# Row maxima transposed in the score banks, two sequences masked by TensorE, and other orders in the first bodies

**Profiler page.** One profiled execution on the slowest core, in us unless ns is written; L12 is line 12 of the kernel. 1 busy time (PEld: TensorE's weight loads), 2 busy tenths in 40 slices (PEclk: granted clock), 3 DMA queues, 4 the chain that ended last, 5 costly groups with the idle time before them and its releaser, 6 DMA issues.

```text
span 1463.6 us, 34292 instructions
## 1 busy us (share of the span) xinstructions
PE 1384.1 (95%) x13316; PEld 1179.3 (81%) x13316; DVE 1106.3 (76%) x2574; ACT 931.8 (64%) x1857; POOL 1024.1 (70%) x561
## 2 busy tenths in 40 slices
PE   3679999999999999999999999999999999999886
PEld 2457788888888888888888888888888888887775
DVE  3577777878887787788777878887787888877641
ACT  1235766666677666667766666777666667766652
POOL 5167777777876777788677777877777778777750
PEclk7679999999999999999999999999999999999998
DMA  7964445665544566645446665544566655445000
GB/s 99 154 63 56 61 57 72 80 80 63 61 67 65 66 80 80 72 55 70 64 63 78 80 80 55 68 67 66 66 80 80 78 52 70 65 56 63 21 20 15
DMA packets 106752, 98.32 MB, mean 67 GB/s; under 512 B 10496, under 2 KB 85216, under 8 KB 106336
## 3 DMA queue, kind: packets, MB, share of 16 engines
q1 hardware_dynamic: 106592, 96.15, 52.0%
HBM read 28.72 MB, written 8.40 MB: 25 GB/s over the span
## 4 chain that ended last, share of the span: by engine, by line
PE 86%; DMA 5%; DVE 4%; SPq 1%; POOL 1%; issue 1%; ACT 1%; DVEq 0%; ACTq 0%; POOLq 0%
PE bank L599 15%; PE bank L611 13%; PE o_bank L558 9%; PE bank L438 7%; PE bank L525 4%; DMA stack<-mTl 4%; PE bank L460 4%; PE bank L654 4%; PE bank L664 4%; PE bank L532 4%; PE bank L488 4%; PE bank L580 3%; PE bank L566 3%; PE bank L500 3%; PE bank L464 2%; PE bank L528 2%
## 5 line engine op out<-in xcount | busy, mean ns | idle before, releaser
L1201 POOL TENSOR_TENSOR pf<-pf 128x2560 f16<-128x2560 f32 x128 | 570.5, 4457 | 6.1 <-ACT pf L802 0.6
L802 ACT ACTIVATE pf<-bank 128x512 f32<-128x512 f32 (+1 forms) x640 | 349.8, 593 | 89.5 <-PE bank L532 43.1
L1006 DVE TENSOR_REDUCE mx<-bank 128x2 f32<-128x512 f32 (+3 forms) x576 | 363.2, 650 | 19.6 <-PE bank L500 15.9
L1195 POOL TENSOR_SCALAR_AFFINE_SELECT pf<-pf 128x1024 f32<-128x1024 f32 x128 | 140.0, 1094 | 296.7 <-ACT pf L802 296.7
L599 PE MATMUL bank<-nT,wfc 128*128 128x256 f32 x1024 | 248.3, 385 | 1.1 <-DVE o_sb L1087 1.1
L611 PE MATMUL bank<-wm,hid 128*128 128x256 f32 x1024 | 245.4, 383 | 0.0
L987 DVE TENSOR_TENSOR bank<-bank,causal 128x256 f32<-128x256 f32 (+1 forms) x384 | 193.0, 518 | 65.5 <-PE bank L488 63.4
L611 PEld LDWEIGHTS bank<-wm,hid 128*128 128x128 f32 x1024 | 187.1, 190 | 25.9
L599 PEld LDWEIGHTS bank<-nT,wfc 128*128 128x128 f32 x1024 | 184.3, 190 | 21.5 <-issue 1.4
L836 ACT ACTIVATE hid<-bank,bfc 128x256 f32<-128x256 f32 x256 | 105.9, 467 | 102.1 <-PE bank L599 101.7
L558 PE MATMUL o_bank<-vp,pf 128*128 128x49 bf16 (+1 forms) x5120 | 164.0, 185 | 1.8 <-POOL pf L1201 1.8
(11 more groups left out here) (98 smaller groups left out, 2270.1 us busy)
## 6 DMA issues: line engine op xcount, KB each, us to landing
stack<-qk_p SPq DMA_DIRECT2D x128, 166.5 KB, 7.3
stack<-qk_p SPq DMA_DIRECT2D x64, 294.5 KB, 5.1
stack<-qk_p SPq DMA_DIRECT2D x128, 128.0 KB, 6.1
xcs<-in_xc_chan SPq DMA_DIRECT2D x32, 333.0 KB, 2.9
xt<-in_x_tok SPq DMA_DIRECT2D x32, 256.0 KB, 3.8
out<-o_sb SPq DMA_DIRECT2D x32, 256.0 KB, 4.0
ct<-in_ctx_tok SPq DMA_DIRECT2D x32, 77.0 KB
cTt<-in_ctx_chan SPq DMA_DIRECT2D x32, 77.0 KB
```

The costliest lines, as they stand in the source:

```text
L802: nc.scalar.activation(dst, src, ACT.Exp, scale=HD ** -0.5).then_inc(t_done, 1)
L1006: v.tensor_reduce(dst, src, AX_X, ALU.max, negate=True).then_inc(s_done, 1)
L1201: g.tensor_tensor(low(pf[q][:, :]), pf[q][:, :], high(pf[q][:, :]), ALU.subtract).then_inc(pl_ready, 1)
```

**Old kernel.**

- time, median of 3: 1466.98 us
- profiled execution: 1465.31 us, its span 1463.6 us
- TensorE matmul busy: 1384.1 us (95%)
- VectorE busy: 1106.3 us (76%)
- ScalarE busy: 931.8 us (64%)
- GpSimd busy: 1024.1 us (70%)

**Task.**

```python
qkv = x @ w_attn + b_attn                       # also ck, cv of the 77 context tokens
w = softmax(q k^T / 4, causal)                  # self attention
cw = softmax(q ck^T / 4 + padding mask)         # cross attention
a = 0.5 * (merge(w v) @ w_o + b_o + merge(cw cv) @ w_o + b_o)
n = layernorm(x + a) * g1 + be1
h = layernorm(n + gelu(n @ w_fc + b_fc) @ w_m + b_m) * g2 + be2
X = h + softmax(h ctx^T / 16) ctx
out = relu(X @ W1^T + b1) @ W2^T + b2 + X
```

**Patch.**

- The transposes of the maxima write score bank 2 instead of the products' bank, and come ahead of `values 0`; `up 3` moves behind row score 17.
- For sequences 0 and 1 TensorE adds the causal mask to the row scores by a matmul of a bf16 identity with the mask; VectorE's mask steps are left out for them.
- TensorE, VectorE and the DMA queue get orders of their own in the third and fourth body (i = 2, 3): TensorE does all row scores and the transposes ahead of the products; the maxima's copy is issued ahead of the next stack.
- For sequence 0 the high parts of the stack are sent ahead of the middle ones; the large weights are loaded after sequence 1's stack, the small ones early; the bias fold and some GpSimd clears come later.
- `take` now keeps each bank's last user in a table.

```diff
+PE_MASKS = 2
...
-        ("num", 16, 2), ("num", 18, 2), ("row", 9, 1), ("row", 12, 1), ("row", 15, 1)),
+        ("num", 16, 2), ("num", 18, 2), ("row", 9, 1), ("row", 12, 1), ("row", 15, 1), ("max", 0, 1)),
...
-    "o": (("pv", 0, 2), ("pv", 1, 2), ("pv", 2, 2), ("pv", 3, 2), ("max", 0, 1)),
+    "o": (("pv", 0, 2), ("pv", 1, 2), ("pv", 2, 2), ("pv", 3, 2)),
...
-            def stack_high(s):
+            def high_parts(s):
                 wait(sp, t_ready, T_BANKS * (s.n - 1))
                 if s.n == 0:
+                    sp.wait_ge(const_dve, N_CONST_DVE)
                     sp.wait_ge(dve_clear, 1)
                     sp.wait_ge(pool_clear, 1)
...
+                    constant_rows(0)
...
+            def stack_high(s):
+                if s.n > 0:
+                    high_parts(s)
+
             def stack_middle(s):
+                if s.n == 0:
+                    high_parts(s)
                 wait(sp, t_ready, T_BANKS * (s.n - 1))
                 sp.wait_ge(qk_mid, s.n + 1)
                 spread(s, 1, PLACES[1], stack_mid)
@@ -312,8 +322,10 @@
                 sp.wait_ge(qk_low, s.n + 1)
                 spread(s, 2, PLACES[2], stack_low)
                 if s.n == 0:
-                    constant_rows()
-                    other_weights()
+                    sp.wait_ge(pool_clear, 3)
+                    constant_rows(1)
+                if s.n == 1:
+                    big_weights()
...
+            def big_weights():
+                for dst, src in ((wfc, w_fc), (wm, w_m), (w1s, w1T), (w2s, w2T)):
+                    sp.dma_start(dst[:, :, :], src).then_inc(w_in, 16)
...
                 sp.dma_start(mask_dram[:, :, :], mask_p[:, :, :]).then_inc(mask_out, 16)
+                small_weights()
                 sp.wait_ge(mask_out, 16)
...
+                do(2, max_rows)
+                do(0, load_x)
+                do(1, stack_middle)
+                do(1, stack_high)
+                do(1, stack_lowest)
+                do(3, load_context)
+                do(2, load_tokens)
...
+            run(sp, body, {0: masks_out}, {3: body_three})
...
-                                              start=a == 0, stop=a == 1, skip_group_check=True)
+                                              start=a == 0, stop=a == 1 and s.n >= PE_MASKS, skip_group_check=True)
+                    if s.n < PE_MASKS:
+                        mm = nc.tensor.matmul(o[:, :, P:S], identb[:, :], causal[:, 0:2, :], start=False, stop=True,
+                                              skip_group_check=True)
...
                 pe.wait_ge(s_done, S_BANKS * (s.n + 1))
                 take(s, "max")
                 for t in range(TB):
-                    mm = nc.tensor.transpose(ob[0:MX, 0, t * P:(t + 1) * P], mx[:, t, :], ident[:, :])
+                    mm = nc.tensor.transpose(at("max", 0)[0:MX, t * P:(t + 1) * P], mx[:, t, :], ident[:, :])
...
                 do(1, row_scores, 16)
+                do(1, row_scores, 17)
                 do(3, up, 3)
+                do(1, max_transposes)
+                do(0, values, 0)
...
+            def body_two(age):
...
+                do(2, numerators, 3, 4)
+                do(1, row_scores, 9)
+                do(1, row_scores, 10)
+                do(1, row_scores, 11)
+                do(1, row_scores, 12)
+                do(1, row_scores, 13)
+                do(1, row_scores, 14)
+                do(1, row_scores, 15)
+                do(1, row_scores, 16)
                 do(1, row_scores, 17)
+                do(1, max_transposes)
                 do(0, values, 0)
-                do(1, max_transposes)
-
-            run(pe, body, {})
+                do(2, products, 0, 0)
+                do(2, products, 0, 1)
+                do(2, products, 1, 0)
+                do(2, products, 1, 1)
+                do(2, products, 2, 0)
+                do(2, products, 2, 1)
+                do(2, products, 3, 0)
+                do(2, products, 3, 1)
...
+            run(pe, body, {}, {2: body_two})
...
             def mask_rows(s, m):
-                if s.n == 0 and m == 0:
+                if s.n < PE_MASKS:
+                    return
+                if s.n == PE_MASKS and m == 0:
                     dve.wait_ge(const_pool, N_CONST_POOL)
                 dve.wait_ge(s_ready, S_BANKS * s.n + m + 1)
                 t = at("row", m)
@@ -987,8 +1077,8 @@
                 v.tensor_tensor(o, o, later, ALU.add).then_inc(s_masked, 1)
 
             def row_max(s, m):
-                if m < 12:
-                    dve.wait_ge(s_masked, 12 * s.n + m + 1)
...
                 do(2, row_max, 16)
+                do(2, row_max, 17)
                 do(3, norm, 3)
-                do(2, row_max, 17)
                 do(2, max_low)
...
+            run(dve, body, {}, {2: body_two, 3: body_three})
...
+            def other_clears():
+                pool.wait_ge(qk_low, 1)
+                g.memset(stack[1][ROW_MASK:ROWS, :, COL_Q:COL_Q + S], 1.0).then_inc(pool_clear, 1)
+                for q in range(QUADS):
+                    pool.wait_ge(pool_clear, 3 + q)
+                    g.memset(pf[q][:, CROSS:QUAD_COLS], 0.0).then_inc(pool_clear, 1)
+                pool.wait_ge(pool_clear, 3 + QUADS)
...
+                if s.n == 0:
+                    other_clears()
```

More of the change, by code:

```diff
@@ L122, in build @@
         causal = sb("causal", [P, 4, P], BF16)
+        identb = sb("identb", [P, P], BF16)
         half_pow = sb("half_pow", [P, TB])
@@ L229, in build, with run @@
         block = ctx.enter_context(nc.Block())
-        def run(eng, body, before):
+        def run(eng, body, before, other):
             def python_body(i):
@@ L236, in python_body @@
                     before[i]()
-                body(lambda age: Seq(i - age, (i - age) // 2, (i - age) % 2, age) if 0 <= i - age < B else None)
+                other.get(i, body)(lambda age: Seq(i - age, (i - age) // 2, (i - age) % 2, age) if 0 <= i - age < B else None)
             for i in range(B + DEPTH):
@@ L330, in _, with constant_rows @@
             sp.dma_start(bos[:, :], b_o.partition_broadcast(P)).then_inc(wo_in, 16)
[L332 to L340, removed]
+            def constant_rows(p):
+                for r in range(2):
+                    for row, col, width in ((2 * r, COL_K, S), (2 * r + 1, COL_C, SE)):
+                        sp.dma_start(stack[p][ROW_MAX + row:ROW_MAX + row + 1, :, col:col + width],
+                                     ones[0:1, 0:width].rearrange("p (o c) -> p o c", o=1)
+                                     .broadcast_to([1, H, width])).then_inc(const_dma, 16)
             def masks_out():
@@ L344, in masks_out, with small_weights @@
                 sp.dma_start(mask_dram[:, :, :], mask_p[:, :, :]).then_inc(mask_out, 16)
+                small_weights()
                 sp.wait_ge(mask_out, 16)
[L347 to L350, removed]
+            def big_weights():
+                for dst, src in ((wfc, w_fc), (wm, w_m), (w1s, w1T), (w2s, w2T)):
+                    sp.dma_start(dst[:, :, :], src).then_inc(w_in, 16)
+            def small_weights():
+                loads = [(bfc[:, :], b_fc), (b1s[:, :], b1), (b2s[:, :], b2), (g1s[:, :], g1), (be1s[:, :], be1),
+                         (g2s[:, :], g2), (be2s[:, :], be2), (g1b[:, :], g1r.partition_broadcast(P)),
                          (be1b[:, :], be1r.partition_broadcast(P)), (bmb[:, :], b_m.partition_broadcast(P))]
@@ L353, in other_weights @@
                     sp.dma_start(dst, src).then_inc(w_in, 16)
-                assert len(loads) == N_LOADS
             def body(age):
@@ L369, in body, with body_three, do @@
                 do(6, store)
-            run(sp, body, {0: masks_out})
+            def body_three(age):
+                def do(a, step, *args):
+                    s = age(a)
+                    if s:
+                        step(s, *args)
+                do(2, max_rows)
[6 more added lines that the diff above has]
+            run(sp, body, {0: masks_out}, {3: body_three})
             for p in range(2):
@@ L414, in released @@
                 return o_done, 2 * n + 2
+            last_use = {}
             def take(s, use, idx=0):
[L418 to L429, removed]
+                place = "o" if use == "pv" else BANK_OF[use, idx]
+                if place in last_use:
+                    pe.wait_ge(*released(*last_use[place]))
+                last_use[place] = use, idx, s.n
             def project(s, step):
@@ L441, in project @@
                 mm.then_inc(qk_ready, 1)
-                if s.n == 0 and step == 2:
-                    bias_fold()
             def bias_fold():
@@ L452, in values @@
             def values(s, step):
-                if isinstance(s.n, int) and s.n == 0:
+                if s.n == 0 and step == 0:
                     pe.wait_ge(wv_in, 16)
+                if s.n == 0 and step == 1:
+                    bias_fold()
                 take(s, "value", step)
@@ L494, in row_scores @@
```

(178 more changed lines are left out.)

**Predicted.** The prediction took TensorE to set the time in the steady part, so the gain had to come from the fill: 4 + 6 + 6 + 1.5 = 17.5 us, giving 1449.5 us, range 1439 to 1459.

**Effect.** Slower: a run takes 2.9% more time than it did.

The changed kernel takes 1509.63 us, the median of four runs (1506.54 to 1515.11), against 1466.73 us; the ratio is 1.0294 (1.0262 to 1.0327). The profiled execution has a span of 1509.2 us, 45.6 us more than before.

A forecast was written before the change was run, and what follows sets the result against it.

The forecast's parts named there:

- second body: In the fill: VectorE sheds twelve masks (6.2 us), maxima no longer wait for values (3.56 us), mask matmuls cost TensorE; 6 us gain.
- steady part: Bodies where TensorE sets the time: transposes ahead of values cover the 2.64 us transfer; 0.05 us in 27 bodies, 1.5 us.
- The rival that was named: Transposes behind up 3 wait for the last row maximum as VectorE lags: 27 us over 30 bodies, some 1479 us; slower: 0.05.
- The fill: Start of the kernel, where masks change for two of 32 sequences: gains of 4, 6 and 6 us forecast.
- First stack: In the fill: with high parts sent first, the qk_p overwrite begins before the last transfer lands; row scores start about 4 us sooner.
- Third body: In the fill: VectorE sheds 6.2 us, maxima skip values, their 6.47 us transfer runs behind the products; 6 us gain.

**Why the prediction was wrong.**

The forecast was 1449.5 us, with a chance of 0.05 for slower; the kernel took 1509.63 us.

**The main cause, and the step that failed.** The prediction said that with the transposes ahead of `values 0` the maxima's transfer of 2.64 us is covered, worth 1.5 us in all. It took the transfer's duration as fixed. It did say, for the second body, that the next stack's transfers would meet the maxima's in the queue, but it gave this meeting no price in the steady part, where it comes back in every body. The second of the maxima's two copies is no longer 2.64 us when it is issued 1.3 us sooner: it then goes out while the next stack's middle and high parts, some 15.5 to 16 us of traffic whose start is tied to another step of TensorE, are still moving, and it takes 5.04 us (median of sequences 3 to 30; 3.98 to 5.91 us). It lands 1.1 us later than before the change (medians, counted from the start of that traffic), and TensorE, which before arrived just as it landed, waits. From 150 us on these waits add up to 42.9 us, against 6.1 us before. The period went from 42.13 to 43.63 us, 43.5 us over 29 periods. With the early transposes, their new bank and `up 3` moved as the only changes to the old kernel the time was 1510.8 us. With `values 0` back ahead of the transposes and all the rest of the change kept it was 1470.99 us. With the changed kernel's orders all kept but the copies held on the queue until `values 0` was done it was 1482.6 us: a later issue, an earlier end.

**What the copies collide with.** Both sides count. When the lowest parts were issued only after the copies had landed, a copy issued as early as in the changed kernel took 3.99 instead of 5.40 us; when the middle parts were taken out from ahead of it, TensorE's waits for copies fell to 1.7 us. Neither helps the time, since the row scores then wait for the parts that were moved (23.6 us from 150 us on, and 145.6 us in the whole run). The second copies of sequences 3 to 30, by trace; the two columns in the middle count from the first transfer of the next stack, and the last four rows are the changed kernel with that one edit:

| kernel | issued at, us | landed at, us (median) | took, us (median, range) |
|---|---|---|---|
| before | 16.2 | 18.8 | 2.59 (2.47 to 3.46) |
| changed | 14.9 | 19.9 | 5.04 (3.98 to 5.91) |
| `values 0` back ahead of the transposes | 16.1 | 18.8 | 2.66 (2.48 to 4.27) |
| copies held on the queue until `values 0` is done | 15.7 | 19.0 | 3.26 (2.53 to 5.41) |
| lowest parts sent only after the copies have landed | 14.9 | 18.6 | 3.67 (3.20 to 4.07) |
| middle parts behind the copies | 14.9 | 17.6 | 2.72 (2.55 to 3.40) |

Transfers issued behind a copy slow it (3.67 against 5.04 us), but only while those ahead of it are still moving: before the change two transfers, and with the middle parts behind the copies five, followed it as closely, and it took 2.59 and 2.72 us. The Trainium skill, "DMA: Bandwidth & Descriptors", section "Queues, rings and completion order", says that on each DMA engine descriptors are consumed in ring order, but that a later one may finish its write before an earlier one. That a transfer issued later can cost an earlier one time, 3.67 against 5.04 us, is in line with this; no run here shows in which order the two ended. Which of the 16 engines is last is not shown either.

**A second price, the clock.** After 6 of the 29 waits from 150 to 1400 us TensorE's granted clock fell to half, 1.2 GHz; before the change it did so nowhere in that stretch. In the changed kernel, in windows of 2 us (PE busy first, granted clock third from the end):

```profile
808.00:810.00 2.00, 1.27 (x8) 1.09 (x9) 0.50 (x1) 0.79 (x1) 0.00 (x0) 0.93 0.91 128
810.00:812.00 2.00, 2.00 (x6) 1.42 (x5) 0.00 (x0) 1.57 (x3) 0.00 (x0) 0.50 0.65 224
812.00:814.00 2.00, 2.00 (x15) 1.85 (x14) 1.61 (x5) 0.93 (x2) 0.59 (x1) 0.72 0.00 1
```

The eight matmuls of `down` right behind this wait, of 1.64 us, took 2.93 us; one body later, after a wait of 1.24 us, they took 1.73 us. The length of the wait alone does not decide it: behind 2.15 us at 1203.6 us the clock stayed full, behind 1.42 us at 1375.5 us it fell. Over the run `down` took 254.4 us instead of 245.4 us. With the copies held back it took 245.4 us again. So the loss of 43.5 us from 149 us on is mostly waiting (42.9 less 6.1 us) and for the rest slower matmuls: from 150 us to the last copies TensorE's idle time went from 9.7 to 44.8 us and its busy time from 1212.3 to 1221.2 us, 44.0 us together. The Trainium skill, "TensorE: Matmul & The Clock Gate", Part 1, has the throttled clock as the default that activity releases; that the clock fell only behind waits here (0.50 at 810 to 812 us) agrees.

**The rival that was named was the wrong one.** The prediction feared that the transposes would wait for a late row maximum. In the changed kernel, TensorE has no wait at the transposes from 150 us on. It also read the steady part as gapless and looked for no loss there beyond that rival; but the rows of that part had the copy landing (869.80 us) just as TensorE started the numerators (869.84 us), so any delay of it had to be paid in full. The gain of 1.5 us was read off that one body too: 0.05 us in 27 bodies is 1.35 us, while the old kernel's waits for the copies from 150 us on add up to 6.1 us. At the forecast duration the early copy could have won those; this does not change the sign.

**The fill: 16 us forecast, none left at 149 us.** Each of three terms was partly right and partly given back.

- First stack, 4 us forecast for sending the high parts first: row scores start at 37.08 instead of 40.24 us, 3.2 us.
- Second body, 6 us forecast for the masks moved to TensorE and the earlier maxima: the copies go out at 57.7 instead of 65.6 us, of which 4.7 us are this body's. But they meet the next stack's traffic, issued from 46 us on, and take 9.32 us where they took 2.77, so the first numerators start at 67.1 instead of 68.4 us.
- Third body, 6 us forecast for all row scores and the copies ahead of the products: the copies go out at 92.0 instead of 104.0 us. Behind the transposes TensorE does `values`, then products in single file, and reaches the next numerators at 106.2 instead of 110.5 us. Between products it waits 1.63 us for VectorE's division, three times. Then it stands for 5.74 us more, because the next stack, issued behind the copies, lands at 112.5 us and holds ScalarE's bias pass and the exponentials behind it:

```profile
106.23 0.77 PE L551 MATMUL bank<-stack 102*128 102x256 bf16 x4
...
113.62 1.14 PE L558 MATMUL bank<-stack 102*77 102x256 bf16 x4 [5.74 <-ACT pf L887]
```

```profile
112.55 0.54 ACT L842 ACTIVATE qk_p<-bank,bqk 128x333 bf16<-128x333 f32 x1 [7.42 <-DMA stack<-qk_p]
```

The third copies go out at 149.0 us in both kernels. With the next stack issued ahead of the copies in that body they go out at 143.1 us: the reordering of the two transfers alone cost 5.9 us. The prediction counted the gain of the copies going first and not the price for the stack going second, though both go through one queue and both gate the next body. How the rest of the lost 12 us divides between the serial products and the lower density of TensorE's work was not tried.

**What to carry to other kernels.**

Before moving a small transfer earlier, look at what the DMA engines carry at the new moment: a 16 KB copy that takes 2.6 us on nearly idle engines took 5 us when issued 1.3 us sooner into the end of a large group of transfers, with more of them right behind it. Where a copy lands just as its reader arrives, its margin is zero even though no wait shows. Take a transfer's duration from rows at the same load, not from the median of the old place.

**What the runs showed that was not expected.**

- A transfer can land later for being issued sooner. Counted from the stack's first part, copies issued at 14.9 us landed at 19.9 us, those issued at 15.7 us at 19.0 us, and those issued at 16.2 us at 18.8 us (medians of 28 bodies each).
- Transfers issued behind a small copy slow it while earlier traffic is still moving: 5.04 us with two of them following within 0.8 us, 3.67 us with none (medians). With the earlier traffic gone they did not: 2.59 us with two behind, 2.72 us with five.
- Waits of TensorE of 1.42 to 3.03 us were followed by about 3 us at half clock in 6 of 29 bodies; others, up to 2.15 us, were not.
